# A Mamba, attention and mixture-of-experts decoder: where the first scan begins, and which engine holds the D term and one tap

## The edit

The order of the arena changes, so that the first three products and chunk 0 of `dx` lie over `xi` and `conv`, which are free once the convolution of batch 3 is done. GpSimd makes them as soon as that is so, ScalarE writes the first decay before batch 3's softplus and VectorE scans unit 0 before it; batch 3's polynomial runs on VectorE. The D term becomes a TensorE matmul of `xc` with a diagonal matrix, started in `ybank` ahead of the states, and ScalarE copies `ybank` out. ScalarE also computes tap 3 with the bias, straight from PSUM, beside its copy of `xi`.

```diff
+SOON = 3
...
         brow = place([L])
+        xdt = place([L])
+        rest = place([L])
+        mid = place([L // 2]).bitcast(BF16)
+        ser = place([IC, L])
+        hs_at = mark + NS * L
+        assert at[0] <= hs_at
+        at[0] = hs_at
         xi = place([IC, TAPS - 1 + L])
         conv = place([IC, L])
+        assert at[0] >= hs_at + 2 * L + SOON * QN * L
         absv = place([IC, L])
...
         lnv = place([IC, L])
-        ser = place([IC, L])
         small = place([IC, L])
-        xdt = place([L])
-        rest = place([L])
-        mid = place([L // 2]).bitcast(BF16)
         assert at[0] <= TOP_AT
...
         Ball = place([NS, L])
+        dx = place([2, L])
         hs = place([RH, QN, L])
-        dx = place([2, L])
         zs = place([IC, L])
...
         xtok = place([TT, D])
+        assert at[0] >= hs_at + IC * (TAPS - 1 + L) + 5 * IC * L
+        diag_d = place([IC, P])
         assert at[0] <= TOP_AT
...
-            pe.wait_ge(set0, 3)
+            pe.wait_ge(set0, 3 + IC)
             pe.wait_ge(parts_done, SEED + B)
...
                     pe.wait_ge(gate_st, SEED + IC * b + c)
+                    nc.tensor.matmul(ybank, diag_d[:, c, :], xc[:, c, tok(b)], start=True, stop=False)
                 if u in ASIDE:
...
                     last = nc.tensor.matmul(ybank, ident, hs[:, u % RH, j, :],
-                                            start=q == 0 and j == 0, stop=q == NQ - 1 and j == QN - 1)
+                                            start=False, stop=q == NQ - 1 and j == QN - 1)
                 last.then_inc(y_done, 1)
...
                     act.wait_ge(conv_done, SEED + IC * (b - 1) + c + 1)
-                    nc.scalar.activation(xi[:, c, TAPS - 1:], bank[c % 2][:, :], ACT.Copy).then_inc(xi_out, 1)
+                    nc.scalar.activation(xi[:, c, TAPS - 1:], bank[c % 2][:, :], ACT.Copy)
+                    nc.scalar.activation(conv[:, c, :], bank[c % 2][:, :], ACT.Identity, bias=conv_b[:, c:c + 1],
+                                         scale=conv_w[:, c, TAPS - 1:TAPS]).then_inc(xi_out, 1)
...
                 convolved(b + 1)
+
+            def decay(b, u):
+                c, q = u // NQ, u % NQ
+                for j in range(QN):
+                    n = q * QN + j
+                    last = nc.scalar.activation(dA[:, u % RA, j, 1:], delta[:, c, tok(b, L - 1, 1)], ACT.Exp,
+                                                scale=A_neg[:, c, n:n + 1])
+                last.then_inc(da_done, 1)
+
             x_rows(B - 1)
+            act.wait_ge(a_ready, 2)
+            act.wait_ge(da0, 1)
+            decay(0, 0)
             softplus(B - 1)
             logarithm(B - 1)
-
-
-            act.wait_ge(a_ready, 2)
-            act.wait_ge(delta_done, SEED + B)
-            act.wait_ge(da0, 1)
+            act.wait_ge(da0, 2)
+            act.wait_ge(parts_done, SEED + B)
+            decay(0, 1)
...
+                def keep_y(b, c):
+                    act.wait_ge(y_done, SEED + UNITS * b + NQ * (c + 1))
+                    act.wait_ge(gate_done, SEED + IC * b + c - 1)
+                    nc.scalar.activation(gate[:, c % 2, :], ybank, ACT.Copy).then_inc(gate_st, 1)
+
                 for u in range(UNITS):
-                    c, q = u // NQ, u % NQ
-                    act.wait_ge(scan_done, SEED + UNITS * b + u - RA + 1)
-                    pass_on(act, "act")
-                    for j in range(QN):
-                        n = q * QN + j
-                        last = nc.scalar.activation(dA[:, u % RA, j, 1:], delta[:, c, tok(b, L - 1, 1)], ACT.Exp,
-                                                    scale=A_neg[:, c, n:n + 1])
-                    last.then_inc(da_done, 1)
+                    if not first_batch or u >= RA:
+                        act.wait_ge(scan_done, SEED + UNITS * b + u - RA + 1)
+                        if first_batch:
+                            act.wait_ge(delta_done, SEED + B)
+                        pass_on(act, "act")
+                        decay(b, u)
+                    if u >= NQ + 2 and u % NQ == 2:
+                        keep_y(b, u // NQ - 1)
+                    if u == 2 and not first_batch:
+                        keep_y(b - 1, IC - 1)
                     if u - 2 in ASIDE:
...
                 batch(b, False)
+            act.wait_ge(y_done, SEED + UNITS * B)
+            act.wait_ge(gate_done, SEED + IC * B - 2)
+            nc.scalar.activation(gate[:, (IC - 1) % 2, :], ybank, ACT.Copy).then_inc(gate_st, 1)
...
-            with pool.Fori(0, B) as b:
+            pool.wait_ge(ld_small, 16)
+            for c in range(IC):
+                nc.gpsimd.tensor_scalar(diag_d[:, c, :], ident, D_skip[:, c:c + 1], 1.0, ALU.mult, ALU.mult).then_inc(set0, 1)
+
+            with pool.Fori(0, B - 1) as b:
                 pool.wait_ge(u_done, SEED + b + 1)
...
-            pool.wait_ge(delta_done, SEED + B)
+            pool.wait_ge(xc_done, SEED + IC * B)
+            pool.wait_ge(conv_done, SEED + IC * B)
+            pool.wait_ge(delta_done, SEED + 1)
...
                     c, q = u // NQ, u % NQ
+                    if first_batch and u == SOON:
+                        pool.wait_ge(delta_done, SEED + B)
                     if q == 0:
...
                     dve.wait_ge(xi_out, SEED + IC * b + c + 1)
-                    dve.wait_ge(xc_done, SEED + IC * (b - 1) + c + 1)
-                    w = TAPS - 1
-                    nc.vector.tensor_scalar(conv[:, c, :], xi[:, c, w:w + L], conv_w[:, c, w:w + 1],
-                                            conv_b[:, c:c + 1], ALU.mult, ALU.add).then_inc(conv_st, 1)
                     for k in range(1, TAPS):
                         w = TAPS - 1 - k
-                        dve.wait_ge(conv_st, SEED + (TAPS - 1) * (IC * b + c) + k)
+                        if k > 1:
+                            dve.wait_ge(conv_st, SEED + (TAPS - 2) * (IC * b + c) + k - 1)
                         nc.vector.scalar_tensor_tensor(
...
                 softplus(b)
+            dve.wait_ge(xi_out, SEED + IC * B)
+            nc.vector.memset(dA[:, 0, :, 0:1], 0.0).then_inc(da0, 1)
             x_parts(B - 1)
...
             dve.wait_ge(brow_out, SEED + B)
-            nc.vector.memset(dA[:, :, :, 0:1], 0.0).then_inc(da0, 1)
-            softplus(B - 1)
-
+            nc.vector.memset(dA[:, 1, :, 0:1], 0.0).then_inc(da0, 1)
...
+            scan(0, 0)
+            dve.wait_ge(u_done, SEED + B)
+            nc.vector.tensor_scalar(ser, absv, -0.25, 1.0 / 3.0, ALU.mult, ALU.add).then_inc(ser_st, 1)
+            dve.wait_ge(ser_st, SEED + B)
+            nc.vector.tensor_tensor(ser, ser, absv, ALU.mult).then_inc(ser_done, 1)
+            softplus(B - 1)
+
             def residual(b, t):
...
                     nc.vector.bn_aggr(mv[:, t, :], stats[:, t, :]).then_inc(mv_done, 1)
-
-            def skip_rows(b, c):
-                dve.wait_ge(y_done, SEED + UNITS * b + NQ * (c + 1))
-                dve.wait_ge(gate_done, SEED + IC * b + c - 1)
-                nc.vector.scalar_tensor_tensor(gate[:, c % 2, :], xc[:, c, tok(b)], D_skip[:, c:c + 1],
-                                               ybank, ALU.mult, ALU.add).then_inc(gate_st, 1)
...
             def batch(b, first_batch):
-                scan(b, 0)
+                if not first_batch:
+                    scan(b, 0)
                 for u in range(UNITS):
...
                         nc.vector.tensor_tensor(hs[:, u % RH], hs[:, u % RH], Cp, ALU.mult).then_inc(hc_done, 1)
-                    if u and u % NQ == 0:
-                        skip_rows(b, u // NQ - 1)
                     if u in GATE_AT:
                         gated(b, GATE_AT.index(u))
-                    if not first_batch and u == 0:
-                        skip_rows(b - 1, IC - 1)
                     if not first_batch and u == 1:
...
                 batch(b, False)
-            skip_rows(B - 1, IC - 1)
             gated(B - 1, IC - 1)
...
```

## What the kernel has to compute

```python
xi, z = split(x @ in_proj_w.T)                     # 512 channels each
xc = silu(causal_conv(xi, conv_w, 4 taps) + conv_b)
dt, Bm, Cm = split(xc @ x_proj_w.T)                # 64, 16 and 16 columns
delta = softplus(dt @ dt_proj_w.T + dt_proj_b)
h = exp(delta * A) * h + delta * Bm * xc           # over tokens, 16 states a channel
y = sum_n(h * Cm) + xc * D
out = (y * silu(z)) @ out_proj_w.T
```

## The kernel as it stood

| what | us |
|---|---|
| median of 3 runs (lowest, highest) | 1342.65 (1342.64, 1343.33) |
| the profiled execution | 1340.85 |
| its span | 1339.0 |
| busy: TensorE, VectorE, ScalarE, GpSimd | 1111.5, 901.2, 684.3, 644.5 |

### One profiled run, no edit

The page is one execution under the profiler, slowest core; times in us unless marked ns, Lnnn a source line. Parts: engine busy times, 40 slices in busy tenths (PEclk is TensorE's granted clock), DMA queues, the critical chain, the costliest instruction groups (busy, mean ns, idle before and its releaser), DMA issues.

```text
span 1339.0 us, 17239 instructions
## 1 busy us (share of the span) xinstructions
PE 1111.5 (83%) x5106; PEld 614.2 (46%) x5107; DVE 901.2 (67%) x1393; ACT 684.3 (51%) x1191; POOL 644.5 (48%) x398
## 2 busy tenths in 40 slices
PE   6755078888788788888999999999956999999990
PEld 2221023343333234334333434434446999999980
DVE  4888699999999999977766677766154323323225
ACT  3555446546655755642666565676522344334322
POOL 0222599899899899942324234221012333333322
PEclk9887599899899999998999999999977999999995
DMA  5100110300200110018244433420591111111115
GB/s 178 64 1 1 73 74 0 126 0 17 101 24 16 63 63 16 0 49 267 93 147 138 144 122 124 125 84 14 187 375 39 36 35 39 35 35 37 34 32 188
DMA packets 59694, 107.08 MB, mean 80 GB/s; under 512 B 11270, under 2 KB 40374, under 8 KB 57330
## 3 DMA queue, kind: packets, MB, share of 16 engines
q1 hardware_dynamic: 48474, 89.44, 19.9%
q0 software_dynamic: 8784, 14.46, 3.7%
q10 hardware_dynamic: 2384, 2.56, 0.5%
HBM read 84.10 MB, written 24.46 MB: 81 GB/s over the span
## 4 chain that ended last, share of the span: by engine, by line
PE 50%; issue 12%; DVE 12%; POOL 10%; DMA 2%; ACT 2%; ACTq 0%; DVEq 0%; POOLq 0%; SPq 0%
PE bank L1023 11%; PE bank L1034 10%; POOL arena L1332 8%; PE bank L840 4%; PE bank L853 4%; PE bank L828 4%; PE bank L842 3%; PE bank L744 3%; DVE arena L1531 3%; DVE arena L1573 3%; PE bank L811 2%; PE bank L795 2%; PE bank L867 1%; PE bank L921 1%; PE bank L720 1%
## 5 line engine op out<-in xcount | busy, mean ns | idle before, releaser
L1332 POOL TENSOR_TENSOR arena<-arena 128x1024 f32<-128x1024 f32 x128 | 297.5, 2357 | 3.0 <-POOL arena L1325 2.6
L1531 DVE TENSOR_TENSOR_SCAN arena<-bank,arena 128x1024 f32<-128x1024 f32 x128 | 290.5, 2276 | 9.1 <-ACT bank L1144 9.1
L744 PE MATMUL bank<-arena,cst 128*128 128x512 f32 x512 | 246.4, 615 | 0.4
L1144 ACT ACTIVATE bank<-arena 128x511 f32 (+1 forms) x256 | 165.5, 680 | 135.8 <-DVE arena L1531 135.5
L1608 DVE CUSTOM_DVE_ANT_0 arena<-bank,arena 128x512 bf16<-128x512 f32 x256 | 172.7, 688 | 87.8 <-PE bank L828 87.1
L1192 ACT ACTIVATE arena<-bank 128x512 f32<-128x512 f32 x256 | 151.7, 598 | 109.0 <-PE bank L842 105.3
L720 PE MATMUL bank<-arena,onehot 96*128 (+1 forms) x256 | 81.4, 401 | 108.0 <-DVE arena L1573 94.7
L1269 ACT ACTIVATE arena<-bank,arena 128x128 f32<-128x128 f32 x312 | 89.2, 368 | 141.0 <-PE bank L1023 141.0
L1023 PE MATMUL bank<-arena 128*128 128x128 f32 x1248 | 147.4, 277 | 0.9 <-DVE arena L1823 0.9
L744 PEld LDWEIGHTS bank<-arena,cst 128*128 128x128 f32 x512 | 100.5, 198 | 99.5 <-issue 82.9
L1023 PEld LDWEIGHTS bank<-arena 128*128 128x128 f32 x1248 | 143.9, 193 | 1.6 <-DVE arena L1823 0.9
(11 more groups left out here) (203 smaller groups left out, 1453.1 us busy)
## 6 DMA issues: line engine op xcount, KB each, us to landing
arena<-b_rows SPq DMA_DIRECT2D x16, 1024.0 KB, 4.7
arena<-in_we SPq DMA_DIRECT2D x16, 1024.0 KB, 13.3
arena<-oper SPq DMA_DIRECT2D x31, 448.0 KB, 6.7
oper<-arena SPq DMA_DIRECT2D x84, 128.0 KB, 2.0
arena<-in_mask SPq DMA_DIRECT2D x4, 1024.0 KB, 5.5
arena<-in_maskT SPq DMA_DIRECT2D x4, 1024.0 KB, 5.7
arena<-results SPq DMA_DIRECT2D x8, 512.0 KB, 6.7
arena<-inv_rows POOLq DMA_DIRECT2D x15, 256.0 KB, 5.2
```

The costliest lines, as they stand in the source:

```text
L744: last = nc.tensor.matmul(ybank, ident, hs[:, u % RH, j, :], start=q == 0 and j == 0, stop=q == NQ - 1 and j == QN - 1)
L1144: last = nc.scalar.activation(dA[:, u % RA, j, 1:], delta[:, c, tok(b, L - 1, 1)], ACT.Exp, scale=A_neg[:, c, n:n + 1])
L1332: nc.gpsimd.tensor_tensor(hs[:, u % RH], dx[:, c % 2:c % 2 + 1, :].broadcast_to([P, QN, L]), Ball[:, q * QN:(q + 1) * QN, :], ALU.mult).th ...
L1531: nc.vector.tensor_tensor_scan(h, banks[:, u % RA * QN * L:(u % RA + 1) * QN * L], h, 0.0, ALU.mult, ALU.add).then_inc(scan_done, 1)
```

## A guess before measuring

From 157 us on VectorE and GpSimd share the limit; before that a chain runs through one batch's softplus to the next. Sum: 1342.65 - 8 - 1.5 - 8.5 + 7.5 = about 1332 us, range 1322 to 1342.

## On the chip

Change in run time: -1.0%.

The changed kernel took 1328.4 us, median of 4 runs (1326.55 to 1329.52), against 1342.64 us before: 0.9896 of the time, 95% interval 0.9883 to 0.991, so 14.2 us less. Its profiled execution took 1326.55 us with a span of 1324.7 us.

What follows compares the result with a forecast made beforehand.

Steps and rivals of the forecast that it cites:

- The D term, put at 8 us: In the scan: 16 instructions of 0.738 us leave VectorE, 11.8 us, of which 8 us counted as GpSimd stands close behind.
- strongest counter-case: Exclusion costs 8.3 us, later polynomial 1 us in each of three batches, GpSimd paces the scan: about 1345 us.
- The early start saves 8.5 us after batch 2's delta: Around batch 3's softplus: early scan, early products and polynomial on VectorE save about 8.5 us up to a running scan.
- The price of the early decay: ScalarE's early decay comes ahead of softplus and costs some 2.7 us, already subtracted in the 8.5 us.
- The early products hold off VectorE's softplus of batch 2, put at 7.5 us: GpSimd's early products, 8.3 us, fall on VectorE's SBUF-only softplus; if they exclude each other, batch 2's delta is 7.5 us later.
- The two cancel, but for the first batch: 1.5 us gained: In the convolution: VectorE's lost tap is cancelled by GpSimd's polynomial starting about 1 us later; only the first batch gains.
- The favourable case of the prediction: The early products slip past batch 2's softplus for nothing: 1324 us.

## Afterwards

### Why the prediction came out nearly right, and the term that was wrong

The prediction was 1332 us, 1322 to 1342; measured were 1328.4 us. The main cause of the 14.2 us is work taken off VectorE in the scan, by the D term: moved alone, it took the kernel from 1340.98 to 1333.28 us, 7.7 us. The tap moved alone gave 2.9 us, and added to the D term 5.2 us. With both and no early start the kernel was 12.9 us faster than before. The early start, the largest part of the diff, was worth next to nothing as built.

- **The D term, put at 8 us: right.** The prediction had VectorE as the limit of the scan and GpSimd close behind, 16 instructions of 0.738 us going and about two thirds of that to be had. The scan shortened by 8.6 us when the D term alone was moved, and by 6.6 us in the changed kernel. Its strongest counter-case, that GpSimd sets the pace and nothing is saved, is refuted by that run.
- **The early start saves 8.5 us after batch 2's delta: right.** From that delta to the first multiplication by C the kernel before needed 33.9 us and the changed one 25.6 us, 8.3 us less. Of it 1.9 us lie before batch 3's delta, where VectorE now makes the polynomial (1.23 + 2.29 us) in place of GpSimd and the selection's first instruction therefore takes 1.22 us in place of 4.75; 6.4 us lie behind it, where decay, products and the first scan are ready. The price of the early decay is in this sum: ScalarE starts the last softplus 2.7 us after the delta, as forecast. One reading was loose: the prediction said that batch 2's delta releases ScalarE at 130.49 us, but that row names TensorE's last projection, which ended then, 0.03 us after the delta.
- **The early products hold off VectorE's softplus of batch 2, put at 7.5 us: right, 6.8 us measured.** Batch 1's delta to batch 2's takes 38.9 us in the changed kernel and 32.1 us when GpSimd is told to wait for batch 2's delta. With that one wait changed the kernel took 1321.27 us, 19.7 us less than the kernel before in place of 14.2. Those instructions of VectorE, whose inputs all lie in SBUF, stretched from 2.3 us to between 3.35 and 4.33 us beside GpSimd; a scan and a multiplication that read PSUM did not, at 2281 and 1201 ns in the scan, where GpSimd was busy for 93.7 of 100 us. The Trainium skill, in "GPSIMD Engine Reference", section "Key points", says that GpSimd "Shares its SBUF interfaces with VectorE" and names as contending those VectorE instructions that have two SBUF inputs or run in a two-port mode; the traces agree for the selection and the sum. Two instructions have one input each: a bf16 copy, 0.28 us alone and 2.32 us beside the products, and the selection's first, 1.21 us alone and 4.98 us beside the polynomial. They fit if they ran in such a mode, which no row shows.
- **"The two cancel, but for the first batch: 1.5 us gained": this is the step that failed.** The prediction took VectorE's shortened convolution to be given back by a polynomial on GpSimd that starts about 1 us later in every round. With the tap moved, each of three rounds is 1 to 1.8 us shorter, 3.3 us between them when it moved alone and 3.6 us in the changed kernel; no gain in the first batch can be told from a spread of 3.4 us with which runs reach it. In the second round the polynomial did start 1.3 us later. But it had held VectorE off for 5.7 us in the last part of the convolution (three taps took 6.45 us instead of 2.33), and it now holds off one instruction of the selection, for 3.75 us (4.97 instead of 1.22 us). In the third round it did not start later at all, because TensorE's clock, which the prediction left out, was also on the path: the inner projection took 5.13 us in the kernel before and 6.78 us with the D term alone moved, and 3.70 us where the tap had moved. Why the clock differed stays open.
- **The forecast was helped by errors that partly cancel.** In the profiled executions, 1339.0 and 1324.7 us long, the way to the first softplus gave 2.0 us, the rounds 3.6 us, the early start 8.3 us less the 6.8 us by which the early products held VectorE off, the scan 6.6 us and the end 0.5 us, 14.2 us in all, against 1.5, 8.5 less 7.5, and 8 us forecast, 10.5 us in all. So the rounds were put too low and the scan too high. The 2.0 us at the head are within the spread there, and the medians carry an uncertainty of nearly 2 us. The scan of the changed kernel, at 417.6 us, is 2.0 us longer than that of the kernel with the D term only. In both pairs of kernels that differ by the tap alone, the one with it has the longer scan, by 1.3 and 1.5 us; these are single traces, and no experiment took that apart. The favourable case of the prediction adds up to 1324.7 us, not 1324.

### What to carry to other kernels

Work that is pulled forward into another engine's idle time is not free if the two share a way into SBUF: before moving it, look at what the neighbour does at that moment and from where it reads. Here the same products made 11 us later, next to instructions with slack, took 5.5 us more off the kernel (19.7 against 14.2 us; 7.1 us between the medians), by one constant in one wait. When a change has several parts, price each alone, and together: the part with the most lines was the one that brought the least, and the tap brought 2.9 us alone and 5.2 us beside the D term.

### What the runs showed of the hardware

- Beside a stream of GpSimd products, VectorE got about one SBUF-only instruction in for each of GpSimd's, and both waited: four products that need 1.26 + 3 x 2.36 = 8.3 us alone took 15.4 us (114.12 to 129.52 us), and the four instructions of VectorE that ran in and just behind that time 6.8 us more than alone (16.2 against 9.4 us). A short instruction is stretched to about the length of its neighbour's: a copy of 0.28 us took 2.32 us beside products of 2.36 us. Beside the polynomial's second instruction on GpSimd (4.51 us) VectorE's `tensor_scalar` took 4.98 us in place of 1.21.
- In 28 us of the first stage of the changed kernel (105 to 133 us) the granted clock of TensorE averaged 0.71, and 0.50 in the 24 us after, in which TensorE was busy for 1.01 us. The D term's first matmul fell just behind that: at 159.34 us it took 1.91 us, and the four records that add the first unit's states behind it 3.58 us, where the same four records take 1.88 us at 166.89 us. VectorE then waited 2.33 us for C to be spread, at 165.17 us. The columns, of the stretches of the changed kernel: busy us and instructions of TensorE, its weight loads, VectorE, ScalarE and GpSimd, then granted clock, DMA share, GB/s.

```profile
105.00:133.00 28.00, 13.01 (x24) 4.16 (x24) 25.07 (x13) 11.51 (x13) 22.08 (x6) 0.71 0.01 1
133.00:157.00 24.00, 1.01 (x2) 0.14 (x2) 18.84 (x12) 15.03 (x19) 1.77 (x1) 0.50 0.04 8
157.00:255.00 98.00, 79.33 (x198) 32.09 (x199) 91.97 (x56) 58.54 (x81) 88.97 (x41) 0.94 0.24 90
```
